# Where head 1's row factors of the first batch come from: a one-hot matmul or the store and broadcast

**Profiler page.** One profiled execution on the slowest core, in us unless ns is written; L12 is line 12 of the kernel. 1 busy time (PEld: TensorE's weight loads), 2 busy tenths in 40 slices (PEclk: granted clock), 3 DMA queues, 4 the chain that ended last, 5 costly groups with the idle time before them and its releaser, 6 DMA issues.

```text
span 605.1 us, 12235 instructions
## 1 busy us (share of the span) xinstructions
PE 594.8 (98%) x4482; PEld 521.2 (86%) x4482; DVE 535.8 (89%) x1203; ACT 327.8 (54%) x1143; POOL 57.2 (9%) x64
## 2 busy tenths in 40 slices
PE   9999999999999999999999999999999999999994
PEld 5677988989898888989989888898989889898994
DVE  1986898998989899898989989899898989989696
ACT  1466456664655637756473655656555463655533
POOL 1300220020202002020010202002020100100001
PEclk9999999999999999999999999999999999999998
DMA  7737215135251423416135341412435042050001
GB/s 211 183 103 292 53 25 155 66 53 158 54 206 44 94 94 71 157 36 175 35 62 201 54 157 25 146 76 53 158 53 158 18 87 108 17 158 1 19 1 35
DMA packets 34059, 58.25 MB, mean 96 GB/s; under 512 B 1720, under 2 KB 26568, under 8 KB 31952
## 3 DMA queue, kind: packets, MB, share of 16 engines
q1 hardware_dynamic: 24672, 47.40, 23.4%
q0 software_dynamic: 8896, 9.45, 9.9%
q10 hardware_dynamic: 432, 0.63, 0.3%
HBM read 60.59 MB, written 5.27 MB: 109 GB/s over the span
## 4 chain that ended last, share of the span: by engine, by line
PE 96%; DVE 2%; ACT 1%; issue 1%; POOL 0%; POOLq 0%; DVEq 0%
PE ps_head L587 74%; PE ps_proj L582 18%; DVE W L750 1%; PE ps_misc L485 1%; PE ps_head L500 1%; PE ps_proj L492 1%; PE ps_rows L527 0%; ACT G L392 0%; PE ps_misc L557 0%; PE ps_rows L513 0%; PE ps_head L506 0%; DVE acc L779 0%; PE ps_misc L565 0%; DVE acc L888 0%; DVE acc L787 0%
## 5 line engine op out<-in xcount | busy, mean ns | idle before, releaser
L587 PEld LDWEIGHTS ps_head<-G,W 128*128 128x128 f32 x4096 | 468.3, 192 | 34.2 <-issue 33.8
L587 PE MATMUL ps_head<-G,W 128*128 128x129 f32 x4096 | 470.7, 275 | 0.0
L750 DVE SCALAR_TENSOR_TENSOR W<-C_bc,cols,adj 128x512 f32<-128x512 f32 x480 | 339.0, 768 | 0.0
L402 ACT ACTIVATE z<-ps_head,row_inv 128x128 f32<-128x128 f32 x508 | 145.3, 369 | 251.7 <-DVE row_inv L768 251.7
L392 ACT ACTIVATE G<-ps_proj,cols 128x128 f32<-128x128 f32 x480 | 131.1, 408 | 0.0
L582 PE MATMUL ps_proj<-V,xT 128*128 128x512 f32 x256 | 121.4, 595 | 0.0
L779 DVE TENSOR_TENSOR acc<-z,acc 128x512 f32<-128x512 f32 x111 | 75.9, 684 | 0.1
L582 PEld LDWEIGHTS ps_proj<-V,xT 128*128 128x128 f32 x256 | 43.5, 191 | 31.8 <-issue 30.7
L329 POOL TENSOR_TENSOR rstd<-var_eps,small 128x4 f32<-128x4 f32 x15 | 15.5, 1032 | 477.9 <-DVE var_eps L810 477.9
L765 DVE TENSOR_SCALAR row_sum<-ps_head 128x4 f32<-128x4 f32 x127 | 20.0, 157 | 41.5 <-PE ps_head L587 41.3
L768 DVE RECIPROCAL row_inv<-row_sum 128x4 f32<-128x4 f32 x127 | 22.6, 178 | 4.4
(11 more groups left out here) (79 smaller groups left out, 107.5 us busy)
## 6 DMA issues: line engine op xcount, KB each, us to landing
C_bc<-rows_dram SPq DMA_DIRECT2D x15, 1536.0 KB, 8.7
adj<-in_adjT POOLq DMA_DIRECT2D x16, 512.0 KB, 5.9
C_bc<-rows_dram SPq DMA_DIRECT2D x15, 512.0 KB, 5.4
x_in<-in_x SPq DMA_DIRECT2D x16, 256.0 KB, 2.7
out<-result SPq DMA_DIRECT2D x15, 256.0 KB, 2.5
xT<-in_xT SPq DMA_DIRECT2D x3, 1024.0 KB, 10.9
C_bc<-first_dram SPq DMA_DIRECT2D x1, 1024.0 KB, 6.6
rows_dram<-rows SPq DMA_DIRECT2D x4, 256.0 KB
```

The costliest lines, as they stand in the source:

```text
L402: a = act.activation(z[h % 2][:, ic, :], head_out(h, slice(0, D))[:, ic // 2, ic % 2, :], ACT.Copy, scale=row_inv[h % 2][:, ic:ic + 1])
L587: return pe.matmul(ps_head[n % 2][:, ic // 2, o:o + COLS], W[n % NP][:, jc, ic * P:(ic + 1) * P], G[(n // H) % 2][:, jc, n % H, :], start= ...
L750: dve.scalar_tensor_tensor(out=W[n % NP][:, jc, :], in0=C, scalar=t_cols[:, jc, h:h + 1], in1=adj[b % 3][:, jc, :], op0=ALU.max, op1=ALU.m ...
```

**Starting point.**

- time, median of 3 runs: 607.32 us (607.09 to 607.41)
- profiled execution, its own time: 606.89 us
- its span: 605.1 us
- TensorE matmul busy: 594.8 us (98%)
- VectorE busy: 535.8 us (89%)
- ScalarE busy: 327.8 us (54%)
- GpSimd busy: 57.2 us (9%)
- mean granted TensorE clock: 0.996

**Computes.**

```python
feat_proj = (feats @ fc_w + fc_b).reshape(bs, n, HEADS, dim).transpose(0, 2, 1, 3)
q = feat_proj @ q_w + q_b
k = feat_proj @ k_w + k_b
logits = q + jnp.swapaxes(k, -1, -2)
masked = leaky_relu(logits + (1.0 - adj_mat[:, None]) * NEG, negative_slope=0.01)
attn = jax.nn.softmax(masked, axis=-1)
out = (attn @ feat_proj).transpose(0, 2, 1, 3).reshape(bs, n, HEADS * dim)
out = jax.nn.sigmoid(out @ fp_w + fp_b + feats)
return layernorm(x + out)
```

**Modification.** The constant `EARLY`, the number of heads of the first batch that are spread by a one-hot matmul, goes from 2 to 1. Head 0 is spread as before, into `ps_rows`. Head 1's one-hot matmul into `ps_misc` is gone, and head 1's weights read `C_bc` instead. The first broadcast now holds heads 1 and 2 (512 KB as before, when it held heads 2 and 3), the second heads 3 to 7 (1,280 KB, before 1,024 KB for heads 4 to 7). VectorE waits for the first broadcast ahead of head 1's weights and for the second ahead of head 3's. TensorE's wait in `bias(0)` is for the weights of one head instead of two.

```diff
-    EARLY = 2
+    EARLY = 1
@@
             def spread_first(h):
-                if h == 1:
-                    pe.wait_ge(s_cols, 1)
-                pe.matmul((ps_rows, ps_misc)[h][:], ident_lane[:, h:h + 1].broadcast_to([LANE, P]), first_rows[:],
-                          start=True, stop=True).then_inc(s_C_ps, 1)
+                pe.matmul(ps_rows[:], ident_lane[:, h:h + 1].broadcast_to([LANE, P]), first_rows[:], start=True,
+                          stop=True).then_inc(s_C_ps, 1)
@@
             spread_first(0)
             proj(0, 1)
-            spread_first(1)
             for jc in range(NC):
                 first_head_chunk(jc)
@@
                 elif b == 0 and h in (EARLY, EARLY + FIRST):
-                    dve.wait_ge(s_C[0][h // FIRST - 1], 16)
+                    dve.wait_ge(s_C[0][h != EARLY], 16)
@@
-                C = (ps_rows, ps_misc)[h][:] if early else C_bc[b % 2][:, h, :]
+                C = ps_rows[:] if early else C_bc[b % 2][:, h, :]
```

**Effect.** About level: a run takes 0.38% more time than it did.

| | before | after |
|---|---|---|
| time, median of 13 runs | 606.97 us (604.94 to 607.41) | 608.22 us (605.14 to 610.44) |
| profiled execution, its own time | 606.89 us | 608.08 us |
| its span | 605.1 us | 606.3 us |
| mean granted TensorE clock | 0.996 | 0.991 |

The ratio of after to before is 1.0038, with a 95% interval of 1.0023 to 1.0052: slower by about 2.3 us. The two medians lie only 1.25 us apart, for the times of either kernel fall into groups about 2 us apart. The executions begin in different ways, with TensorE's clock rising earlier or later, so that in the profiles shown here head 0's first weights start anywhere from 13.2 to 16.8 us although the instructions up to there are the same; whole times are therefore compared with care, and stretches of a profile, counted from head 0's first weights, are read first.

The account below looks back on a forecast made before the run. TensorE, almost without a gap from about 38 us, was taken to bound the end, its last wait being for VectorE's clamp at 38.45 us; 0.72 + 1.0 = 1.7 us on 607.3 gave 609.0 us, range 608.0 to 609.9.

Parts of the forecast that it names:

- the two delays of VectorE: VectorE ahead of the row clamp: 0.72 us net from waiting for the first broadcast, about 1.0 us from GpSimd's first residual addition.
- The wait for the broadcast: Ahead of head 1's weights: VectorE idle about 1.69 us, less 0.97 us old idle, so head 3's weights slip 0.72 us.
- the landing of the broadcast: First broadcast, needed by head 1's weights: issued at 16.16 us, landing 4.5 us later, at about 20.66 us.
- the second, larger broadcast: Ahead of head 3's weights: wanted only at about 26 us and should be in time.
- GpSimd's addition: At head 3's weights: the first residual addition slips 1.69 us and now meets them, about 1.0 us more.
- The other way that the forecast allowed for: At head 3's weights: first residual addition does not hold VectorE up, 0.72 us remain, 608.0 us; outcome "same" given 0.25.
- The two passes taken off TensorE: Before head 0 ends: TensorE saves about 1 us, but VectorE will no longer be waiting for that.
- the sum's silent assumption: Row clamp to the end: the sum 0.72 + 1.0 = 1.7 us held only VectorE's delays, no term for TensorE's clock.
- a starting time too high: Whole kernel: the forecast added its 1.7 us to a time before of 607.3 us.

**Why the prediction was right on the whole, and what it left out.**

The forecast was 1.7 us slower, 609.0 us with a range of 608.0 to 609.9; the kernel took 608.22 us and was 0.38% slower (0.23 to 0.52%), about 2.3 us. The direction and the two delays of VectorE were rightly foreseen; that the number came so near is in part luck, as the last paragraph of this section says.

**The main cause.** Head 1's weights now wait for the first broadcast of row factors, and two costs follow. First, VectorE comes 1.38 us later to the clamp of the rows of batches 0 to 3, which TensorE waits for before it transposes them: from head 0's weights to these transposes the kernel takes 23.49 instead of 22.11 us. Of this, 0.33 us are left of the wait itself, and 1.07 us come from an addition of GpSimd that now falls into head 3's weights. Second, TensorE, idle for 2.18 instead of 0.99 us ahead of the transposes, then works at half its clock (granted clock 0.50 from 39 to 42 us, where the kernel before had 1.00), and the 32 passes of the head behind them take 5.38 instead of 3.74 us; from the transposes to the next projection that makes 1.63 us more. Kept busy in that idle time with two matmuls that nothing reads, the changed kernel still took the 1.38 us, but not the 1.63. Nothing after this moment differs (562.6 us in both profiles).

**The wait for the broadcast: right mechanism, half the size.** The forecast had VectorE idle for 1.69 us ahead of head 1, less the 0.97 us that it had been idle ahead of head 0's sums: 0.72 us net. Head 3's weights came 0.33 us later. The term mis-sized is the landing of the broadcast, taken as 4.5 us after its issue from the kernel before and 4.1 in the new one; head 1's weights were 1.36 us late instead of 1.69. The landing varies by some tenths from profile to profile: with one addition of GpSimd left out of the changed kernel it took 4.4 us, and VectorE stood idle 1.53 us at this place instead of 1.28. That the second, larger broadcast would be in time was right: VectorE did not wait for it ahead of head 3's weights.

**GpSimd's addition: right.** About 1.0 us more for head 3's weights was forecast, since GpSimd's first residual addition would slip out of VectorE's idle time into them. They took 5.02 instead of 3.95 us; with that one addition left out they took 3.97 us. The other way that the forecast allowed for, in which the addition does not hold VectorE up and only 0.72 us remain, thereby falls. The Trainium skill, GPSIMD Engine Reference, section "8. Key points", says that GpSimd shares its SBUF interfaces with VectorE and contends with VectorE instructions that have two SBUF inputs. The traces agree: head 3's weights read `C_bc` and `adj`, both in SBUF; before the change they took 3.95 us, 1.24 more than head 1's 2.71, with one addition of 1.28 us wholly inside them, and after it 1.07 us more again with the first addition, of which 1.08 us fell inside. Head 0's weights, which read their row factors from PSUM, lost nothing to an addition of GpSimd of 0.46 us inside them (735 or 736 ns for each of the four instructions).

**The two passes taken off TensorE: right that they bring nothing, for one reason more than given.** The forecast was that VectorE would no longer wait for them. With head 1's weights made from head 0's row factors, without any wait, so that the shorter TensorE program counts, head 3's weights did begin 0.92 us earlier than before the change, but then both additions of GpSimd fell into them (5.71 us), and the stretch to the transposes was still 0.82 us longer than before.

**The clock: left out.** The step that failed is the sum's silent assumption that a later clamp costs its own delay and no more. Behind a longer idle time TensorE can lose its clock, and here that cost 1.63 us, nearly as much as the whole sum of the forecast (1.7). A pure delay of VectorE, put into the kernel before with nothing else changed, gives the half clock too: with 2.36 us of delay and 3.36 us of idle time the stretch behind the transposes took 5.56 instead of 4.07 us. The Trainium skill, TensorE: Matmul & The Clock Gate, Part 1, says "the default state is throttled, and activity releases the throttle"; the granted clock of 0.50 behind the idle time of 2.18 us, and 1.00 again from 43 us on with TensorE at work all the while, agrees. Not every idle time of this length brings the clock down: in the kernel before with 1.55 us of delay, 2.54 us of idle time left it full in the profile.

**Why 2.3 and not 3.0 us.** 1.38 + 1.63 = 3.0 us hold for executions that start alike and in which the clock fell. It did not always fall: with the delay of 1.55 us just named, a profile shows the full clock throughout (4.07 us behind the transposes). Of the 13 times after the change, eight lie at 607.9 to 608.7 us with a mean clock of 0.990 or 0.991, among them the profiled one, which has the half clock once ahead of head 0's weights and again at the transposes; three lie at 609.9 to 610.4 us with 0.993, and two, at 605.14 and 606.89 us, have 0.996 and 0.994. That these two kept the clock at the transposes is likely from their times and mean clocks and is not shown. Besides, the start varies by itself: the 13 times of before lie at 604.9 to 605.5 us (four) or at 606.7 to 607.4 us (nine), and the first three, from which the forecast started, were all of the upper group. From 607.3 us a cost of 3.0 gives 610.3, where three of the times after the change lie; from 605.1 it gives 608.1, where eight lie. So the forecast of 609.0 came near the median by two errors that partly cancel: a cost too small and a starting time too high. Why the clock falls in some executions and not in others stays open here. One hint is that in the kernel before with 1.55 us of delay the six times with a full mean clock are also the shortest, by their length those of the earliest start; that the start decides is not shown.

**What to carry to other kernels.**

A wait taken from one engine to another is priced in the order of the slower engine's program: what it had been idle for anyway is given back (0.97 us here), but work of other engines that used to fall into that idle time moves too, and may now collide (1.07 us here). Where TensorE is the bound, a wait can count twice: read the granted clock in the microseconds after the wait, since a wait that was longer by 1.2 us cost another 1.6 us here at half the clock. Compare stretches of the profile that begin at the first instruction that differs, because the ways in which executions start can hide or double an effect of 0.3%.

**What the runs showed of the hardware that was not expected.**

- An idle time of TensorE of 2.54 us left the clock full in one profile, and one of 2.18 us halved it in three others; its length alone does not tell.
- At the start of an execution the record of the granted clock can't be relied on: it stands at 1.00 in both profiles for the first 8 us, while four passes of 128x512 at 0.93 us took 3.78 us in both, against 1.88 us for four such passes at 42.52 us, and the same 16 passes of the row weights took 3.42 us before and 1.94 us after the change, close to the ratio of the two clock levels.
- The same kernel takes 2 us more or less by its start: with the instructions and data all the same up to there, head 0's weights began at 13.20, 14.48 and 16.34 us in three profiles of the kernel before and its delayed versions, and the times of the kernel before alone lie in groups at about 603.6, 605.1 and 607.0 us. From head 0's weights to the end two profiles agree: 606.3 - 14.55 = 591.75 us after the change, of which 1.63 were the half clock, and 606.6 - 16.54 = 590.06 us with TensorE kept busy.
- Head 3's weight instructions on VectorE, with two inputs in SBUF, stood still for nearly the whole of a GpSimd addition (1.24 us lost to one of 1.28 us). With two additions 0.74 us apart, one such instruction stood still from the first to the end of the second (3.72 us instead of 0.74).
